# Late transposes one step later, and the output weight prepared during the steps

**Profiler page.** One profiled execution on the slowest core, in us unless ns is written; L12 is line 12 of the kernel. 1 busy time (PEld: TensorE's weight loads), 2 busy tenths in 40 slices (PEclk: granted clock), 3 DMA queues, 4 the chain that ended last, 5 costly groups with the idle time before them and its releaser, 6 DMA issues.

```text
span 1805.0 us, 18998 instructions; the slowest of 8 cores (1782.7 to 1805.0 us)
## 1 busy us (share of the span) xinstructions
PE 1698.0 (94%) x7824; PEld 760.6 (42%) x7824; DVE 410.8 (23%) x443; ACT 357.0 (20%) x381; POOL 304.3 (17%) x278
## 2 busy tenths in 40 slices
PE   3997789998779999999999999999999999999999
PEld 1443333443234444444444444444444444444444
DVE  3257445666766000000000010100000000000020
ACT  0255445555440000000000000222000000000000
POOL 3214334444410000000001010684000000001020
PEclk8999877888989999999999999999999999999999
DMA  9832111224125111111113143342111111113131
GB/s 196 133 106 36 24 30 24 47 36 76 24 59 188 56 36 47 35 36 36 47 36 105 47 152 117 76 71 32 45 36 36 46 36 36 35 47 129 54 133 47
DMA packets 48660, 116.67 MB, mean 65 GB/s; under 512 B 5312, under 2 KB 21824, under 8 KB 48448
## 3 DMA queue, kind: packets, MB, share of 16 engines
q1 hardware_dynamic: 22944, 75.60, 12.5%
q0 software_dynamic: 23328, 31.47, 11.1%
q10 hardware_dynamic: 2304, 8.39, 1.3%
HBM read 113.36 MB, written 16.78 MB: 72 GB/s over the span
## 4 chain that ended last, share of the span: by engine, by line
PE 83%; DVE 5%; issue 3%; DMA 3%; ACT 3%; POOL 2%; DVEq 0%; ACTq 0%; POOLq 0%
PE ps L415 61%; PE ps L339 7%; PE ps L366 6%; PE ps L401 3%; DMA wkp_sb<-w_kp 2%; DVE mem L649 2%; PE ps L373 2%; PE ps L317 2%; POOL w L758 1%; PE ps L309 1%; DMA wo_sb<-w_o 1%; ACT cs L490 1%; ACT cs L487 1%; DVE bnd L644 1%; ACT th L488 1%
## 5 line engine op out<-in xcount | busy, mean ns | idle before, releaser
L415 PE MATMUL ps<-h_sb,kr 128*128 128x512 f16 x5120 | 1105.4, 379 | 3.3 <-DVE kr L712 3.3
L415 PEld LDWEIGHTS ps<-h_sb,kr 128*128 128x128 fp8e4 x5120 | 500.9, 98 | 607.6 <-issue 3.8
L430 ACT ACTIVATE h_sb<-ps,tcols_sb 128x1024 f16<-128x1024 f32 x128 | 142.6, 1114 | 1050.8 <-PE ps L415 826.2
L712 DVE TENSOR_SCALAR kr<-kr 128x1024 int32<-128x1024 int32 x80 | 62.7, 790 | 995.6 <-DMA kr<-k1t 796.0
L339 PE MATMUL ps<-xn_sb,w 128*128 128x512 f16 x1024 | 239.4, 391 | 3.3 <-ACT wsum_sb L515 1.3
L792 POOL TENSOR_TENSOR accb<-accb,xr 128x1024 f32<-128x1024 f32 x16 | 37.5, 2344 | 1060.4 <-DMA xr<-x_fm 1060.4
L339 PEld LDWEIGHTS ps<-xn_sb,w 128*128 128x128 fp8e4 x1024 | 101.3, 100 | 135.9 <-issue 44.6
L758 POOL TENSOR_TENSOR w<-k0r 128x1024 fp8e4<-128x1024 fp8e4 x64 | 132.4, 2070 | 103.9 <-DMA k0r<-k0b 59.9
L366 PE MATMUL ps<-xn_sb,kq_sb 128*128 128x512 f16 x512 | 143.7, 445 | 2.3 <-ACT xn_sb L449 2.3
L366 PEld LDWEIGHTS ps<-xn_sb,kq_sb 128*128 128x128 bf16 x512 | 57.0, 112 | 81.2 <-issue 55.8
L785 POOL TENSOR_TENSOR ret_sb<-mem 128x512 bf16<-128x512 f32 x32 | 45.3, 1415 | 253.1 <-DVE mem L652 253.1
(11 more groups left out here) (78 smaller groups left out, 570.3 us busy)
## 6 DMA issues: line engine op xcount, KB each, us to landing
kr<-k1t SPq DMA_DIRECT2D x64, 512.0 KB, 3.3
xt<-x_tm SPq DMA_DIRECT2D x16, 512.0 KB, 12.3
k0r<-k0t POOLq DMA_DIRECT2D x64, 128.0 KB, 2.7
k0r<-k0b POOLq DMA_DIRECT2D x64, 128.0 KB, 2.7
acc_d<-ob SPq DMA_DIRECT2D x8, 1024.0 KB, 4.9
kr<-k2t SPq DMA_DIRECT2D x16, 512.0 KB, 4.1
accb<-acc_d SPq DMA_DIRECT2D x16, 512.0 KB, 4.7
xr<-x_fm SPq DMA_DIRECT2D x16, 512.0 KB, 5.8
```

Of the source, the lines that this page charges most:

```text
L415: mm = e.matmul(ps[:, half * 512:half * 512 + 512], lhsT=w[:, kc, :], rhs=h[:, kc, half * 512:half * 512 + 512], start=(kc == 0), stop=(kc ...
L430: e.activation(out, bank(key), AF.Relu, scale=scale).then_inc(drained[U[key][1]], 1)
L712: e.tensor_scalar(w, w, 7, PM1, op0=ALU.logical_shift_left, op1=ALU.bitwise_xor).then_inc(r_kr, 1)
```

**Starting point.**

| | before |
|---|---|
| time, median of 3 | 1802.53 us (1800.97 to 1918.71) |
| profiled execution | 1806.6 us; span of its slowest core 1805.0 us |
| spans of the cores | 1782.7 to 1805.0 us |
| PE busy | 1698.0 us, 94% |
| DVE / ACT / POOL busy | 410.8 / 357.0 / 304.3 us |
| chain that ended last | PE 83%, DVE 5%, issue 3%, DMA 3%, ACT 3%, POOL 2% |

**Reference program.**

```python
xn  = layernorm(x)                              # over 1024 features
key, value, query = xn@Wk+bk, xn@Wv+bv, xn@Wq+bq
kp  = tanh(key@Wkp+bkp)*phase_scale ; qp = tanh(query@Wqp+bqp)*phase_scale
mr  = cumsum(value*cos(kp)) ; mi = cumsum(value*sin(kp))     # within chunks of 64 tokens
r   = (mr*cos(qp) + mi*sin(qp)) / sqrt(1024)
att = xn + (layernorm(r)*ln_g + ln_b) @ Wo + bo
h   = concat([xn, -xn])                         # k0, k1, k2: boolean, weights +1/-1
h   = relu(s0 * h@w(k0))*2 ; h = relu(s1 * h@w(k1))*2       # 4096 wide, twice
out = x + att + s2 * h@w(k2)
```

**Change tried.** The transposes of token tiles 8 to 15 are asked for in steps 7 to 14 instead of 6 to 13, while their normalization stays where it was. The output weight goes first to a buffer of its own, `wor`, over dead fusion weights, in step 13; its bias product runs in step 18, the scaling in steps 18 and 19, the column sums in step 21, and the centring, from `wor` to `wo`, in steps 22 to 24. ScalarE takes the squares of the first token tile in step 28 and not after the last step. Buffers move to make this possible, and with them the conditions under which the first weights of layer 1 are loaded.

```diff
-UNIT_XT = {6 + i: 8 + i for i in range(8)}
+UNIT_XT = {7 + i: 8 + i for i in range(8)}
+U_BIAS, U_SUM = 18, 21
...
+    wor = sb("wo_raw", [128, 8, 1024], BF16, O_H1 + 49152)
...
-            if u == 27:
+            if u == U_BIAS:
                 e.wait_ge(d_wo, 16)
...
-            if u == 30:
+            if u == U_SUM:
                 e.wait_ge(r_wog, 8)
...
-                    mm = e.matmul(ps, lhsT=ones[:], rhs=rsq[t % 2][:, i, :], start=(i == 0), stop=(i == 7))
+                    mm = e.matmul(ps, lhsT=ones[:], rhs=rsq[min(t, 1)][:, i, :], start=(i == 0), stop=(i == 7))
...
+        def squares(t):
+            e.wait_ge(r_ret, NU if t else 15)
+            if t == 0:
+                full(e, ("q", 27))
+            if t >= 2:
+                full(e, ("s2", t - 1))
+            e.activation(rsq[min(t, 1)][:], ret[:, t // 2, :, (t % 2) * 512:(t % 2) * 512 + 512],
+                         AF.Square).then_inc(r_rsq, 1)
...
+            if u >= 24:
+                e.wait_ge(r_woc, u - 23)
             relu(e, ("l0", 0, u), h1[:, u, :], tcol("sg", 0))
...
+            if u == 28:
+                squares(0)
...
-            if u == 31:
+            if U_SUM < u < U_SUM + 4:
                 emptied(e, ("wosum",))
-                for kc in range(8):
-                    e.tensor_tensor(wo[:, kc, :], wo[:, kc, :], wsum[:], op=ALU.add).then_inc(r_woc, 1)
+                full(e, ("q", u + 1))
+                for kc in range(3 * (u - U_SUM) - 3, min(3 * (u - U_SUM), 8)):
+                    e.tensor_tensor(wo[:, kc, :], wor[:, kc, :], wsum[:], op=ALU.add).then_inc(r_woc, 1)
             memory(u)
-            if u == 27 or u == 28:
+            if U_BIAS <= u < U_BIAS + 2:
                 full(e, ("wobias",))
-                for kc in range(4 * u - 108, 4 * u - 104):
-                    e.tensor_scalar(wo[:, kc, :], wo[:, kc, :], col("lng", kc), None, op0=ALU.mult).then_inc(r_wog, 1)
+                for kc in range(4 * (u - U_BIAS), 4 * (u - U_BIAS) + 4):
+                    e.tensor_scalar(wor[:, kc, :], wor[:, kc, :], col("lng", kc), None, op0=ALU.mult).then_inc(r_wog, 1)
...
-            if u == 24:
-                full(e, ("q", 23))
-                e.dma_start(wo[:].rearrange("p k n -> p (k n)"), wo_in).then_inc(d_wo, 16)
+            if u == 13:
+                e.wait_ge(r_xntm, 16)
+                e.dma_start(wor[:].rearrange("p k n -> p (k n)"), wo_in).then_inc(d_wo, 16)
```

More of the change, by code:

```diff
@@ L200, in build @@
     wo = sb("wo_sb", [128, 8, 1024], BF16, O_KQ)
-    wsum = sb("wsum_sb", [128, 1024], F32, O_KQ + 16384)
+    wor = sb("wo_raw", [128, 8, 1024], BF16, O_H1 + 49152)
+    wsum = sb("wsum_sb", [128, 1024], F32, O_RET + 28672)
     ob = [sb(f"ob{i}", [128, 4, 512], F32, O_KQ + 16384 + 8192 * i) for i in range(2)]
[L203 to L207, removed]
+    rsq = [sb(f"rsq{i}", [128, 8, 512], BF16, (O_KQ + 16384, O_TMP + 14336)[i]) for i in range(2)]
+    mean2 = sb("mean2", [128, 512], F32, O_TMP)
+    var2 = sb("var2", [128, 512], F32, O_TMP + 2048)
+    rs2 = [sb(f"rs2_{i}", [128, 512], F32, O_TMP + 10240 + 2048 * i) for i in range(2)]
+    po = [sb(f"po{i}", [128, 512], F32, O_TMP + 22528 + 2048 * i) for i in range(3)]
     h2 = sb("h2_sb", [128, 32, GT], F16, O_KQ)
     NKR = 6
-    kr = [sb(f"kr{i}", [128, 32, 128], U8, O_TMP + 4096 * i) for i in range(NKR)]
+    kr = [sb(f"kr{i}", [128, 32, 128], U8, O_TMP + (4096, 16384, 0, 8192, 12288, 20480)[i]) for i in range(NKR)]
     accb = [sb(f"accb{i}", [128, GT], F32, O_XN + 4096 * i) for i in range(4)]
-    xr = [sb(f"xr{i}", [128, GT], F32, (O_WV, O_TMP + 4096 * NKR)[i]) for i in range(2)]
+    xr = [sb(f"xr{i}", [128, GT], F32, (O_WV, O_TMP + 24576)[i]) for i in range(2)]
     C = dict(bv=0, bkp=8, bqp=16, psn=24, lng=32, bo=40, s=48, eps=52, eps2=53, hpi=54)
@@ L358, in pe_prog @@
                     for kc in range(8):
-                        mm = e.matmul(ps[:, n:n + 1], lhsT=wo[:, kc, n * 128:n * 128 + 128],
+                        mm = e.matmul(ps[:, n:n + 1], lhsT=wor[:, kc, n * 128:n * 128 + 128],
                                       rhs=bkq16[:, 16 + kc:17 + kc], start=(kc == 0), stop=(kc == 7))
@@ L380, in pe_prog @@
                     for kc in range(8):
-                        mm = e.matmul(ps[:, h * 512:h * 512 + 512], lhsT=ones[:], rhs=wo[:, kc, h * 512:h * 512 + 512],
+                        mm = e.matmul(ps[:, h * 512:h * 512 + 512], lhsT=ones[:], rhs=wor[:, kc, h * 512:h * 512 + 512],
                                       start=(kc == 0), stop=(kc == 7))
@@ L501, in act_prog @@
                 xt_evac(UNIT_XT[u + 1])
-            if u == 26:
+            if u + 1 == U_BIAS:
                 key = ("wobias",)
@@ L511, in act_prog @@
                 v_evac(u + 1)
-            if u == 29:
+            if u + 1 == U_SUM:
                 key = ("wosum",)
@@ L528, in mean_of @@
             e.activation(mean2[:], bank(("s1", t)), AF.Identity, scale=1.0 / D).then_inc(drained[U["s1", t][1]], 1)
-        squares(0)
         mean_of(0)
@@ L693, in scaled @@
                 e.wait_ge(r_rs2, t + 1)
+            if n == 2:
+                e.wait_ge(r_ret, NU)
             if n >= 3:
@@ L822, in load_kr @@
             n = kr_n[key]
-            if n < 2:
-                full(e, ("s2", 2))
-            elif n < 4:
+            if n == 0:
+                e.wait_ge(r_ret, NU)
+            elif n == 1:
                 full(e, ("s2", 3))
-            elif n == 4:
+            elif n == 2:
                 e.wait_ge(r_rs2, NT)
-            elif n == 5:
+            elif n == 3:
+                e.wait_ge(r_acc, 24)
+            elif n < NKR:
                 e.wait_ge(r_acc, 32)
@@ L847, in load_acc @@
             e.dma_start(xr[n % 2][:], x_fm[rows, ts]).then_inc(d_xr[n % 2], 16)
-        for h in range(6):
+        for h in range(8):
             store_acc(h)
[L851 to L856, removed]
+            for n in {4: (0,), 5: (1,), 6: (2, 3), 7: (4, 5)}.get(h, ()):
+                load_kr(kr_keys[n])
         for gr in range(2):
```

**Predicted.** Between weight fusion and large layers, TensorE was taken as the bounding engine, repeatedly stopped by VectorE. Gains 46 + 12 + 11 + 17 - 8 = 78, plus some 6, made 84 us, so 1718 us, range 1696 to 1740.

**Outcome.** Run time went down by 2.9%.

| | before | after |
|---|---|---|
| time, median | 1803.72 us (6 runs) | 1762.58 us (6 runs, 1751.43 to 1966.33) |
| ratio | | 0.9711, 95% interval 0.9693 to 0.973 |
| PE busy, slowest core | 1698.0 us | 1681.3 us |
| DVE busy, slowest core | 410.8 us | 456.7 us, same 443 instructions |
| spans of the cores | 1782.7 to 1805.0 us | 1719.8 to 1749.9 us |

Three of the six executions were disturbed on one die, as two of the six of the kernel before were; the ratio leaves them out, and the others took 1751.4 to 1753.2 us, and 1801.0 to 1803.9 us before. So the change gave about 51 us (1803.0 less 1752.4, the medians of these) where 84 us were forecast.

A forecast was written before the change was run, and what follows sets the result against it.

The forecast's parts named there:

- transposes: Steps with transposes: asked for one step later, a step takes about 9.5 us instead of about 15; eight steps give about 46 us.
- clock: Granted clock stayed at 0.81 after the stop-and-go of the transposes; part returns if the stops go, taken as 12 us.
- the load of the output weight: TensorE's 8.4 us wait for the loaded output weight goes, with about 3 us of slow matmuls behind it: 11 us.
- its centring and the squares: Output weight's centring: the 12.1 us wait goes, with the slow matmuls and the squares behind it, giving about 17 us.
- VectorE overfilled: Steps 18 to 24: moved scaling and centring overfill VectorE, so TensorE waits perhaps 8 us, counted as a loss.
- slow first matmuls: TensorE's slow first matmuls after each stop: some 6 us more gained.
- The strongest way to no gain: Denser steps wholly at 0.81 clock, overfilled VectorE holding later ones, large layers losing clock for a while: about 1785 us.

**Why the prediction was right in its parts and wrong in its sum.**

The forecast was 1718 us with a range of 1696 to 1740, as a sum of five gains and a loss: transposes 46, clock 12, the load of the output weight 11, its centring and the squares 17, VectorE overfilled -8, and 6 for slow first matmuls. Measured were 1751.4 to 1753.2 us, ratio 0.9711.

**The main cause of the gain is the broken loop between VectorE and TensorE at the transposes, and this was right.** The normalization of the next token tile stood behind the previous step's scan, which needed that step's matmuls; each step took some 15 us, and with the transposes asked for one step later it takes 9.74. With this part of the change alone the kernel went from 1796.1 to 1748.75 us, 47.4 us, where 46 were forecast. The forecast's own figures (15 less 9.5 us, eight times) make 44. In the profiles of the kernel before and the whole change, the time from step 5 to step 15 fell from 144.3 and 145.3 us, on the two cores with the highest mean clock, to 93.9 us. Some of that comes back in the 47.4 us: the transposes alone leave the load of the weight late, and TensorE waits 14.8 to 16.5 us for it, where those two cores of the kernel before had waited 12.0 and 14.0 us.

**Output weight and squares: the sum was right, 20.3 us against a forecast of 20** (11 + 17 - 8), with some luck in the parts. With this part alone the kernel took 1775.88 us. The waits for the load (8.4 us on the core that was read, 12.0 and 14.0 us on those two) and for the centred weight (12.1 us) went, but the wait for the squares grew from 2.5 to 4.9 us. VectorE's surplus did come back as TensorE's waits: in the whole change 10.0 us for the scaled weight ahead of the column sums, where it was 5.6, and 6.1 us for the weight differences of GpSimd, where there was none. The two parts add up: 47.4 + 20.3 = 67.7 us, and on a chip where no core has a low clock the whole change took the kernel from 1795.3 to 1727.4 and 1728.0 us, 67.6 us.

**Clock: wrong in sign, and this is the step that failed.** The forecast read 0.81 on one core after the stop-and-go of the transposes and took it for a consequence of these stops, of which 12 us would come back when they go. In the same 40 us another core stood at 1.00, which the forecast had beside it. The runs show that the low clock did not go with the stops of the transposes; it moved. It comes as a stretch of some 160 us at 0.81, on some pairs of neighbouring cores and some chips only: on two other chips no profiled core had it. Where it appears, it cost the kernel before about 8 us (1803.0 us against 1795.3 to 1796.1), since part of it fell into steps that waited for VectorE: there a core with it and one without did the same 309 matmuls in 100 us. In the changed kernel it falls into dense matmuls, at full price: 10 us in the output product and 18 us in layer 1 and after on the slowest core, which took 1749.9 us while the cores without it took 1720 to 1723. Between chips the time differs by 25 us (1752.4 against 1727.7). So 25 - 8 = 17 us of the 67.6 us were given back, and about 51 remained. **That the stretch at 0.81 now meets dense matmuls is the main cause of the shortfall.** The clock term was -17 us where +12 was forecast.

The rest of the shortfall is the 6 us for slow first matmuls, which were counted twice: the 15 us a step came from a window that already held them, and the terms of the output weight named theirs. With 67.6 us for the four terms that make 66 in the forecast (46 + 11 + 17 - 8), the sum is 67.6 - 17 = 51 in place of 66 + 12 + 6 = 84.

The strongest way to no gain had named the 0.81 clock in the dense steps and a while into the large layers, for 1785 us. The mechanism did come, but for 160 us only and on some cores, so it cost 25 us and not the 67 us that this way had reckoned with.

**What the stops of the changed kernel have to do with it.** With the wait for the scaled weight and the wait for the squares filled by 72 useless matmuls, the kernel is 2 us faster where there is no stretch (1725.8 us), and with one stop of 5 us more in layer 1 it is 7 to 8 us slower (1734.6 to 1736.8). A stop is thus not enough. On chips with stretches, every stretch in the profiles began just behind half-speed matmuls that followed a stop, in the changed kernel at about 446 us behind the wait for the squares in four of eight pairs. It was absent there with the stops filled, but another began at 110 us, and that kernel still took 1745.7 and 1747.3 us in two of three executions. What makes a pair of cores fall into the stretch behind one stop and not behind another, and on one chip and not on another, stays open.

**What to carry to other kernels.**

Where an engine's product is asked for in the step that just made it, look at the order in the producer's program: asking for it one step later can break a loop by one changed line, and here did 70% of the gain where no core had a low clock (47.4 of 67.6 us). Work moved off the end into steps whose second engine is already full comes back as waits there, so set its VectorE time against that engine's slack. For a kernel on all cores, read every core's span and clock before and after: a low clock that costs little while another engine sets the pace costs its full price once the matmuls are dense, and clock lost on one core of one profile is not a gain to be counted on.

**What the runs showed of the hardware.**

A pair of neighbouring cores can go to a granted clock of 0.81, between TensorE's levels of 1.2 GHz (0.50) and 2.4 GHz (1.00), for some 160 us, 154 matmuls of 512 columns in 40 us in place of 187, and return to 1.00 while all eight cores are dense. The Trainium skill, page "TensorE: Matmul & The Clock Gate", section "Seeing it yourself", describes a limiter at 13/16 that takes a whole die once three of its cores are dense, and holds while the load lasts. The level agrees with the trace's 0.81; the reach and the length do not: pairs went alone, and layers 1 and 2 ran dense on all eight cores at 1.00 for over 1000 us.

VectorE took 45.9 us more for the same 443 instructions on the slowest core (410.8 to 456.7 us). About half of that is the choice of core: before, that core had its dense steps at 0.81, and cores 6 and 7, without such a stretch, took 434.6 and 435.0 us, so against these it is 22 us. One step after the change shows where it goes (timeline of core 0):

```profile
203.95 2.45 POOL L771 TENSOR_TENSOR w<-k0r 128x1024 fp8e4<-128x1024 fp8e4 x1
204.64 2.84 DVE L648 SCALAR_TENSOR_TENSOR th<-th,cols_sb,n 128x1024 f32<-128x1024 f32 x1
```

The angle reduction, 1.28 us at its shortest, took 2.84 us: it began inside GpSimd's subtraction and ended at 207.48, 1.08 us after that one ended. On core 0, 24 of the 32 angle reductions began inside a GpSimd instruction and took 2.38 us on average, the other 8 took 1.28; on core 6 before, 15 began inside one. The Trainium skill, page "SBUF — State Buffer", section "SBUF: two separate sides", says that a GpSimd instruction that reads SBUF and a VectorE instruction with two SBUF inputs exclude each other for a whole instruction; these two rows agree. When steps get denser, the two engines meet more often, so a slack read from the sparse steps of before is too large.
